# Softmax denominators from GpSimd's sums of two key tiles, expert values turned by transfers, and layer statistics moved behind the last maxima

## The diff under test

Three things change, in both feed-forward stages.

- Denominators: per group GpSimd adds the two key tiles of PT into PTsum (two buffers); TensorE multiplies the columns of ones with PTsum, in half as many matmuls, in a step of its own ("sums") one group later, for the last group behind vmix3. Exp waits for the sums before it overwrites a slot of PT. ScalarE's copy of den moves from the last values step to the last sums step.
- Projections: the transpose on VectorE goes. SyncE issues 16 transfers, one per row tile and expert, each of 128 rows of 64 floats, from pv to pvT; the zero rows of pvT are set once. pv loses its zero column.
- Statistics: "stats" moves from behind vmix1 to behind the last sums, and so behind the last maxima; "normalize" goes behind "weights".

```diff
--- before.py
+++ after.py
@@ -53,21 +53,21 @@
 
 NG, GH = 4, 4
 BETWEEN = {0: ["v", "mT1", "blocks"], 1: ["xT", "aT"], 2: ["low", "gate", "pv0"], 3: [("qk", 0), "omix1"],
-           4: [("qk", 2)], 5: [("shift", 1), ("qk", 4)], 6: [("shift", 3), ("qk", 6)], 7: [("shift", 5), ("qk", 7), "vmix0"], 8: [("shift", 7)]}
+           4: [("sums", 0), ("qk", 2)], 5: [("shift", 1), ("qk", 4)], 6: [("sums", 1), ("shift", 3), ("qk", 6)], 7: [("shift", 5), ("qk", 7), "vmix0"], 8: [("sums", 2), ("shift", 7)]}
 AFTER = {2: [("top", 0), "omix0", "pv1", ("top", 1)], 3: [("top", 2), ("qk", 1)],
          4: [("shift", 0), ("top", 3), "mix", "res", ("qk", 3)],
          5: [("shift", 2), "pvT", ("qk", 5)], 6: ["mT0", ("shift", 4)],
-         7: [("shift", 6), "vmix1", "stats"], 8: ["vmix2", "vmix3", "denT", "normalize", "weights"]}
+         7: [("shift", 6), "vmix1"], 8: ["vmix2", "vmix3", ("sums", 3), "stats", "denT", "weights", "normalize"]}
 STAGE_OF = {"denT": "attend", "weights": "attend", "blocks": "output", "aT": "output", "res": "output", "mT1": "attend", "hold": "attend", "v": "attend", "stats": "norm", "normalize": "norm"}
 STAGE_OF.update({f"omix{j}": "output" for j in range(2)})
 FFN_ORDER = [("attend", "hold")]
 for k in range(9):
     if k < 8:
         FFN_ORDER.append(("attend", ("scores", k)))
-    FFN_ORDER += [(STAGE_OF.get(what, "front"), what) for what in BETWEEN.get(k, ())]
+    FFN_ORDER += [("attend" if what[0] == "sums" else STAGE_OF.get(what, "front"), what) for what in BETWEEN.get(k, ())]
     if k and k % 2 == 0:
         FFN_ORDER.append(("attend", ("values", k // 2 - 1)))
-    FFN_ORDER += [(STAGE_OF.get(what, "front"), what) for what in AFTER.get(k, ())]
+    FFN_ORDER += [("attend" if what[0] == "sums" else STAGE_OF.get(what, "front"), what) for what in AFTER.get(k, ())]
 FFN_BANKS, side = {}, 0
 for stage, what in FFN_ORDER:
     name, c = what if isinstance(what, tuple) else (what, None)
@@ -80,7 +80,9 @@
     elif name == "scores":
         FFN_BANKS[what] = [(f"ST{c}{t}", 4 + t) for t in range(NT)]
     elif name == "values":
-        FFN_BANKS[what] = [(f"at{c}", 6)] + ([("den", 7)] if c == 0 else [])
+        FFN_BANKS[what] = [(f"at{c}", 6)]
+    elif what == ("sums", 0):
+        FFN_BANKS[what] = [("den", 7)]
 
 
 def ffn_jobs(stages):
@@ -249,7 +251,7 @@
         mask_of = [sb(f"mask{k}", [P, NT, 2, H, E]) for k in range(2)]
         mix = sb("mix", [P, H, NT, E, 2])
         mixT = sb("mixT", [P, H, NL])
-        pv = sb("pv", [P, NT, E, 2, DH])
+        pv = sb("pv", [P, NT, E, DH])
         pvT = sb("pvT", [P, NL, DH])
         vm = sb("vm", [P, DH, NL])
         v = sb("v", [P, DH, NT * H])
@@ -258,6 +260,7 @@
         nmT = sb("nmT", [NPAIR // 2, 2, 2, L], F32R)
         PT = sb("PT", [P, 8, NT, L])
         attn = sb("attn", [P, 2080])
+        PTsum = sb("PTsum", [P, 2, GH, L])
         den = sb("den", [P, L])
         rden = sb("rden", [P, NT * H])
         maskw = sb("maskw", [P, E, NT * H])
@@ -365,12 +368,15 @@
         egate_ready = sem("egate_ready")
         mixT_ready = sem("mixT_ready")
         bdv_ready = sem("bdv_ready")
-        pvT_ready = sem("pvT_ready")
+        pvT_in = sem("pvT_in")
+        vmix_done = sem("vmix_done")
         qkhi_ready = sem("qkhi_ready")
         v_ready = sem("v_ready")
         maskT_ready = sem("maskT_ready")
         maskP_in = sem("maskP_in")
         den_ready = sem("den_ready")
+        PTsum_ready = sem("PTsum_ready")
+        sums_done = sem("sums_done")
         bdo_ready = sem("bdo_ready")
         aT_ready = sem("aT_ready")
         masks_done = sem("masks_done")
@@ -531,6 +537,13 @@
                                 sp.wait_ge(bdo_ready, 4 * n)
                             for j in range(GH):
                                 sp.dma_start(maskP[32 * j:32 * j + 32, :, :], maskT[j::GH, :, :]).then_inc(maskP_in, 16)
+                        elif front is not None and what == "pvT":
+                            n = front + phase * B
+                            all_moved(sp, jobs, ("pv0", "pv1"), i)
+                            if n:
+                                sp.wait_ge(vmix_done, n)
+                            for n_e in range(NT * E):
+                                sp.dma_start(pvT[2 * n_e::32, :, :], pv[:, n_e // E, n_e % E, :]).then_inc(pvT_in, 16)
                         elif (what == "mT0" and front is not None) or (what == "mT1" and attend is not None):
                             half = int(what[2])
                             moved(sp, jobs, what, i)
@@ -559,7 +572,7 @@
             def constants():
                 for e in range(E):
                     pool.memset(tie[:, e:e + 1], float(E - e)).then_inc(const_done, 1)
-                pool.memset(pv[:, :, :, :, :], 0.0).then_inc(const_done, 1)
+                pool.memset(pvT[:, :, :], 0.0).then_inc(const_done, 1)
                 pool.memset(mix[:, :, :, :, :], 0.0).then_inc(const_done, 1)
                 step.link(pool.memset(ones[:, :, :], 0.0))
                 for g in range(NG):
@@ -650,6 +663,19 @@
                             pool.sem_inc(keys_free, 1)
                             pool.tensor_copy(keyh[:, :], xTh[:, :])
                             pool.tensor_copy(keyl[:, :], xTl[:, :]).then_inc(keys_held, 1)
+                        elif attend is not None and what[0] == "values":
+                            g, n = what[1], attend + phase * B
+                            for t in range(NT):
+                                moved(pool, jobs, f"ST{2 * g + 1}{t}", i)
+                            if g >= 2:
+                                pool.wait_ge(sums_done, 3 * n + g - 1)
+                            elif n and g == 0:
+                                pool.wait_ge(sums_done, 3 * n)
+                            elif n:
+                                pool.wait_ge(den_ready, n)
+                            slot = GH * g % 8
+                            pool.tensor_tensor(PTsum[:, g % 2, :, :], PT[:, slot:slot + GH, 0, :], PT[:, slot:slot + GH, 1, :],
+                                               ALU.add).then_inc(PTsum_ready, 1)
                         elif norm is not None and what == "stats":
                             pool.wait_ge(var_ready, norm + (2 * phase * B + 1))
                             pool.tensor_tensor(rstd[:, :], vare[:, :], neg_half16[:, 0:NT], ALU.pow).then_inc(rstd_ready, 1)
@@ -888,11 +914,6 @@
                         step.link(last)
                         dve.transpose(mixT[:, :, :], mix[:, :, :, :, :].rearrange("p h n e x -> p h (n e x)")).then_inc(mixT_ready, 1)
 
-                    def values_turned():
-                        all_moved(dve, jobs, ("pv0", "pv1"), i)
-                        dve.transpose(pvT[:, :, :].rearrange("p l d -> p d l"),
-                                      pv[:, :, :, :, :].rearrange("p n e x d -> p d (n e x)")).then_inc(pvT_ready, 1)
-
                     def low_part(c):
                         b = jobs.bank(f"qk{c}")
                         dve.wait_ge(qkhi_ready, NPAIR * n + (c + 1))
@@ -914,8 +935,6 @@
                             top_two(c)
                         elif what == "mix":
                             value_mix()
-                        elif what == "pvT":
-                            values_turned()
                         elif name == "qk":
                             low_part(c)
                         elif name == "shift":
@@ -1014,6 +1033,9 @@
                     def probabilities(c):
                         if c >= 4:
                             filled(act, jobs, f"at{c // 2 - 2}", i)
+                            act.wait_ge(PTsum_ready, NG * (attend + phase * B) + (c // 2 - 1))
+                        elif attend + phase * B:
+                            act.wait_ge(PTsum_ready, NG * (attend + phase * B))
                         slot = 2 * c % 8
                         for t in range(NT):
                             act.activation(PT[:, slot:slot + 2, t, :], read(f"ST{c}{t}")[:, :].rearrange("p (a i) -> p a i", a=2),
@@ -1025,15 +1047,13 @@
                             last = act.activation(attnT[:, half, :, :].rearrange("p l (q n g) -> p n q l g", q=NQ, n=NT)[:, :, :, :, g],
                                                   o[:, L * half:L * half + L].rearrange("p (n q l) -> p n q l", n=NT, q=NQ), ACT.Copy)
                         last.then_inc(freeing(f"at{g}"), 1)
-                        if g == NG - 1:
-                            act.activation(den[:, :], read("den")[:, 0:L], ACT.Copy).then_inc(den_ready, 1)
 
                     def high_part(c):
                         act.activation(qkh[:, c, :, :], read(f"qk{c}")[:, :].rearrange("p (a t) -> p a t", a=2),
                                        ACT.Copy).then_inc(qkhi_ready, 1)
 
                     def expert_values(t):
-                        act.activation(pv[:, t, :, 0, :], read(f"pv{t}")[:, :].rearrange("p (e d) -> p e d", d=DH),
```

(24 more changed lines are left out.)

## What the kernel has to compute

```python
x = x + 0.5 * ffn(layernorm(x), Wq, Wk, Wv, Ws, Wd, Wo)
x = x + deltanet(layernorm(x), ...)          # chunks of 64, four heads
x = x + 0.5 * ffn(layernorm(x), Wq, Wk, Wv, Ws, Wd, Wo)

def ffn(x, Wq, Wk, Wv, Ws, Wd, Wo):          # H, DH, E, K = 16, 64, 8, 2
    q = einsum('btc,hdc->bhtd', x, Wq)
    k = einsum('btc,hdc->bhtd', x, Wk)
    w, sel = top_k(einsum('btc,hec->bthe', x, Ws), K)
    mix_v = einsum('bthk,bthke->bthe', sigmoid(w), one_hot(sel, E))
    proj_v = einsum('btc,edc->bted', x, Wv)  # the "projections" pv
    v = einsum('bthe,bted->bhtd', mix_v, proj_v)
    probs = softmax(einsum('bhid,bhjd->bhij', q * DH ** -0.5, k), axis=-1)
    attn = einsum('bhij,bhjd->bihd', probs, v)
    _, sel_o = top_k(einsum('btc,hec->bthe', x, Wd), K)
    mask_o = one_hot(sel_o, E).sum(axis=3)
    return einsum('bthe,bthd,efd->bthf', mask_o, attn, Wo).sum(axis=2)
```

## The kernel as it stood

| what | value |
|---|---|
| time, median of 3 runs | 1162.32 us (1161.11 to 1172.2) |
| the profiled execution's own time, and its span | 1166.23 us, 1164.2 us |
| mean granted TensorE clock | 0.931 of full speed |
| busy: TensorE / VectorE / ScalarE / GpSimd | 1026.5 / 792.9 / 542.2 / 268.1 us |
| in 250 to 350 us (first attention stage): TensorE, VectorE, ScalarE, GpSimd | 94.97, 81.66, 56.03, 27.38 us of 100, granted clock 1.00 |
| chain that ended last, by engine | PE 60%, DVE 26%, issue 5%, ACT 5%, POOL 3% |
| of it by line: DVE negm L905, DVE pvT L893, PE L1248 | 7%, 6%, 3% |
| SyncE's queue | 15600 packets, 6.06 MB, 2.1% of 16 engines' span |
| transfers within a turn, issue to landing | qkh<-nmT 2.0 KB: 1.7 us; maskP<-maskT 32.0 KB: 1.8 us |
| ScalarE, mean: vm from PSUM 128x512, attn from PSUM 128x256 | 598 ns (150 to 420 us), 656 ns |

### Its profile

How to read it: one execution, slowest core, us unless ns; L and a number is a source line. 1 busy time by engine, 2 the same in 40 slices (tenths; PEclk the granted TensorE clock), 3 DMA queues, 4 the chain that set the end, 5 groups by cost and what they waited for, 6 DMA issues and landing times.

```text
span 1164.2 us, 31884 instructions
## 1 busy us (share of the span) xinstructions
PE 1026.5 (88%) x13722; PEld 817.0 (70%) x13722; DVE 792.9 (68%) x1463; ACT 542.2 (47%) x1104; POOL 268.1 (23%) x271
## 2 busy tenths in 40 slices
PE   4698999999999976799999988788999999999994
PEld 3577777777777754677777776566777777777774
DVE  4768878788787743556555556468788887888721
ACT  2255564655646542333322333144656556465552
POOL 7102322223212222111101111111224212242211
PEclk8699999999999995988888988789999999999996
DMA  4000000000000000000000000000000000000001
GB/s 105 1 2 7 2 7 2 6 6 2 7 2 6 7 4 3 2 3 3 3 2 3 3 3 2 2 2 1 7 5 4 7 2 6 3 5 7 2 7 41
DMA packets 16553, 8.49 MB, mean 7 GB/s; under 512 B 7072, under 2 KB 16416, under 8 KB 16416
## 3 DMA queue, kind: packets, MB, share of 16 engines
q1 hardware_dynamic: 15600, 6.06, 2.1%
q10 hardware_dynamic: 816, 0.39, 0.1%
HBM read 3.04 MB, written 1.05 MB: 4 GB/s over the span
## 4 chain that ended last, share of the span: by engine, by line
PE 60%; DVE 26%; issue 5%; ACT 5%; POOL 3%; DMA 0%; SPq 0%; POOLq 0%; DVEq 0%; ACTq 0%
PE bank L1398 9%; PE bank L1243 8%; DVE negm L905 7%; DVE pvT L893 6%; PE bank L1287 6%; PE bank L1220 4%; PE bank L1229 3%; DVE qkl L899 3%; PE bank L1248 3%; PE bank L1231 3%; PE bank L1230 3%; POOL vm L635 2%; ACT yT L1089 2%; PE bank L1211 2%; PE bank L1304 2%
## 5 line engine op out<-in xcount | busy, mean ns | idle before, releaser
L905 DVE TENSOR_REDUCE negm<-bank 128x2 f32<-128x512 f32 x256 | 164.9, 688 | 47.4 <-PE bank L1220 47.3
L1019 ACT ACTIVATE PT<-bank 128x512 f32<-128x512 f32 x256 | 151.7, 600 | 38.2 <-PE bank L1231 29.5
L660 POOL TENSOR_TENSOR bdv<-mixT,own_half 128x512 f32<-128x512 f32 x64 | 84.5, 1355 | 245.4 <-DVE mixT L889 245.4
L1032 ACT ACTIVATE qkh<-bank 128x512 fp32r<-128x512 f32 x128 | 76.8, 600 | 137.5 <-PE bank L1213 135.6
L667 POOL TENSOR_TENSOR bdo<-maskP,own 128x512 f32<-128x512 f32 x64 | 98.8, 1575 | 179.3 <-DMA maskP<-maskT 179.3
L1243 PE MATMUL bank<-PT,v 128*32 128x256 f32 x2048 | 127.5, 389 | 1.6 <-ACT PT L1019 1.6
L899 DVE TENSOR_TENSOR qkl<-bank,qkh 128x512 fp32r<-128x512 f32 x128 | 88.4, 690 | 52.8 <-ACT qkh L1032 52.4
L1025 ACT ACTIVATE attn<-bank 128x256 f32<-128x256 f32 x128 | 70.0, 656 | 95.3 <-PE bank L1243 95.3
L1229 PE MATMUL bank<-qkh,keyh 128*128 128x512 f32 x256 | 111.7, 436 | 1.1 <-issue 0.6
L1243 PEld LDWEIGHTS bank<-PT,v 128*32 128x32 f32 x2048 | 89.9, 167 | 31.0 <-issue 15.2
L1220 PE MATMUL bank<-xTh,qkh 128*128 128x256 f32 x512 | 96.3, 305 | 14.3 <-DVE negm L905 13.8
(11 more groups left out here) (215 smaller groups left out, 1920.6 us busy)
## 6 DMA issues: line engine op xcount, KB each, us to landing
qkh<-nmT SPq DMA_DIRECT2D x128, 2.0 KB, 1.7
maskP<-maskT SPq DMA_DIRECT2D x64, 32.0 KB, 1.8
x<-L_attn_hidden_states SPq DMA_DIRECT2D x1, 896.0 KB, 9.1
out<-x SPq DMA_DIRECT2D x1, 896.0 KB, 4.8
bdv<-L_ffn_Wq SPq DMA_DIRECT2D x1, 512.0 KB, 5.4
bdv<-L_ffn_Wk SPq DMA_DIRECT2D x1, 512.0 KB, 7.0
bdv<-L_ffn_Wv ACTq DMA_DIRECT2D x1, 256.0 KB, 5.4
bdv<-L_ffn_Wo SPq DMA_DIRECT2D x1, 256.0 KB, 7.5
```

The lines of the kernel that those rows point to most:

```text
L905: dve.tensor_reduce(negm[:, :, h], bank[b][:, :].rearrange("p (n j) -> p n j", n=NT), X, ALU.max, negate=True).then_inc(free[b], 1)
L1019: act.activation(PT[:, slot:slot + 2, t, :], read(f"ST{c}{t}")[:, :].rearrange("p (a i) -> p a i", a=2), ACT.Exp, scale=DH ** -0.5).then_i ...
```

## Expected

TensorE was taken to bound the attention stages, busy about 95 of 100 us. Gains of 28 us (matmuls) and 23 us (waits), minus 13 us (exposed batch end), made 38 us, less about 2 us at the start: 1126 us, range 1104 to 1150.

## Measured

The edit cost 0.51% of the run time.

The kernel after takes 1171.17 us (median; 1162.37 to 1177.97), the kernel before, beside it, 1165.36 us: ratio 1.0051, 95% interval 1.0027 to 1.0076. It is slower by half a per cent where 1126 us was forecast. One execution, of 1149.19 us with the kernel without sums, was in a slower state of the chip and is in no ratio.

A forecast was written before the change was run, and what follows sets the result against it.

The forecast's parts named there:

- The transpose of the projections leaves VectorE, and TensorE's wait for the last maxima (1.4 us a batch) vanishes.: Attention stages: without the 4.5 us transpose, this wait and some of that for qkl go, 23 us over sixteen batches.
- the forecast's worst case: Transfers pv to pvT: serialised at 1.8 us each they take 29 us, losing 4 us a batch, about 1185 us; slower 0.07.
- Half of the denominator matmuls are worth 1.7 us a batch.: TensorE, attention stages: sixteen matmuls of 0.86 us leave the chain four times a batch; 28 us over sixteen batches.
- Copying the denominators last costs 0.8 us a batch.: End of each batch: ScalarE's vmix eviction (0.6 us) and denominator copy (some 0.4 us) are exposed; 13 us lost in all.
- GpSimd is a quarter busy, so its 11 us of sums a batch cost nothing: GpSimd, each batch: four added sums of about 2.7 us each, 11 us, on an engine a quarter busy; no loss counted.
- The 4.5 us that leave VectorE bring it forward.: VectorE, each batch: running 4.5 us earlier removes the maxima wait and some of the qkl wait, 23 us over sixteen batches.
- The rival that normalize, now behind weights, lengthens VectorE's run: Follow-up rival, VectorE from denominators to qkl: normalize's place adds 0.65 us; put ahead again, about 1140 us; no chance given.

## Review

### Why the prediction was wrong: the sums on GpSimd hold VectorE up

It forecast 1126 us, a gain of 38 us; measured was 1171.17 against 1165.36 us, ratio 1.0051 (1.0027 to 1.0076).

The main cause is that GpSimd's sum for the first group of heads runs beside VectorE's gdif operation in the search for the two largest gates, and holds it up. gdif took 0.69 us before and 2.74 us after, and ended 0.55 us after the sum, from which it needs nothing. It stands ahead of the first qkl (the subtraction by which VectorE empties the bank that TensorE wants for its next projection); that wait of TensorE grew from 0.4 to 2.0 us a turn. With only this one sum cut to an eighth of its columns gdif took 0.83 us, the wait was 0.4 us again and the time 1145.38 us, ratio 0.982. With all sums taken out the ratio was 0.979, with the sums as the only change 1.023.

The steps of the prediction, one by one:

- *The transpose of the projections leaves VectorE, and TensorE's wait for the last maxima (1.4 us a batch) vanishes.* Right. With the transfers alone a steady turn, from one copy of the denominators to the next, fell from 48.6 to 47.1 us, 18 us in the twelve of them, and the time to 1129.86 us, ratio 0.970; 13 us of that lie between the two stages and aren't put down to the change. The transfers cost nothing that a wait of TensorE shows: they don't follow each other at the 1.8 us each of the forecast's worst case, since in the kernel after SyncE issued a turn's sixteen in 9.3 us from 268.15 us on, and the first product that reads them began at 295.01 us.
- *Half of the denominator matmuls are worth 1.7 us a batch.* Mis-sized, by a factor of about three. The chain has 0.57 us for the halved group where it had 0.86, so 1.2 us a batch at most. Beside the transfers alone (47.08 us a turn in the mean of twelve), the kernel with the one sum cut short (47.16 us) pays the 0.6 us wait for the copy of the denominators and loses only 0.08: the halved matmuls bring 0.5 us (an estimate from these turns). That a step of its own costs the matmuls around it something is argued from the steps from one to the next: the last matmul of the values group is followed after 0.31 us instead of 0.20.
- *Copying the denominators last costs 0.8 us a batch.* Right: TensorE waits 0.6 us for the copy, in every turn. So the matmuls saved and the copy exposed cancel, and the sums had nothing to win here even without the collision.
- *GpSimd is a quarter busy, so its 11 us of sums a batch cost nothing (they have no term in the sum).* This step failed. The sums took what was forecast (2.6 us each), and GpSimd had the time; but its busy share says nothing of what its operations do to VectorE. The profile before already showed the effect: beside GpSimd's bdo operations (the block operands spread from maskP) gsel took 1.75 us and gdif of L867 1.16 us, where operations of the same shape took 0.69 us without GpSimd beside them. The forecast didn't compare these rows (timelines of GpSimd, then VectorE, of the kernel before):

```profile
261.73 6.44 POOL L667 TENSOR_TENSOR bdo<-maskP,own 128x512 f32<-128x512 f32 x4 [8.49 <-DMA maskP<-maskT]
...
264.01 1.16 DVE L867 TENSOR_TENSOR gdif<-gate,gmax 128x512 f32<-128x512 f32 x1
265.20 1.75 DVE L868 SCALAR_TENSOR_TENSOR gsel<-gdif,tie 128x512 f32<-128x512 f32 x1
266.99 0.69 DVE L870 TENSOR_REDUCE grank<-gsel 128x64 f32<-128x512 f32 x1
...
272.06 0.69 DVE L875 TENSOR_TENSOR gdif<-gdif,gmax 128x512 f32<-128x512 f32 x1
272.79 0.69 DVE L876 SCALAR_TENSOR_TENSOR gsel<-gdif,tie 128x512 f32<-128x512 f32 x1
```

- *The 4.5 us that leave VectorE bring it forward.* Only where it was behind. Each turn its run starts anew when the transposed denominators arrive; before the change it waited 3 us for them (18.1 us in six turns), after it 3.4 (20.4 in six). From there to qkl it had 1.29 us to spare before. After, TensorE reaches its wait 14.0 us behind the arrival of the denominators instead of 14.7, because the first group's denominator matmuls now stand behind that wait; so only about 0.6 us were left to spare, and the sum took 2.05. The difference is the 1.5 us that the wait grew.

The clock came on top. TensorE's granted clock was 1.00 throughout the steady turns before. After, six of twelve turns have a stretch at the lower level (1.2 GHz) soon after the wait for qkl, and take 50.1 us instead of 48.65: 1.5 us each, 9 us together. In the four kernels with the wait back at 0.4 us the steady turns ran without it. That the longer wait brings the dip is argued from this and not shown by itself.

The sum for a steady turn: 48.6 us before; 1.5 less by the transfers; 1.5 more by the wait for qkl (9.7 instead of 2.0 us in five turns); some 0.1 by the sums steps and the copy: 48.7 us, measured 48.65. Without the dips the kernel would stand about where it was (an estimate from this sum); with them it is slower.

The rival that normalize, now behind weights, lengthens VectorE's run is refuted: put ahead again, the kernel took 1167.57 us, ratio 1.005, and VectorE's run from the reciprocal of the denominators to qkl was 15.23 us as before the swap. What stays open: between the transfers alone and the kernel without sums (0.970 and 0.979, with intervals that overlap) the steady turns are alike. Of the 15.6 us between the two profiled spans 11.3 lie between the two stages, where the mean granted clock was 0.91 and 0.86 (450 to 760 us); no run shows what sets it there.

### What to carry to other kernels

Work moved to an idle GpSimd isn't free for VectorE: look up which two-input VectorE operations already run long beside GpSimd (here 1.75 us instead of 0.69), and whether one of them stands ahead of what TensorE waits for. Taking work off an engine shortens only the stretch between two points where that engine waits for others. When several parts are changed together, run each alone: here one part took 1.5 us off each steady turn of 48.6, and another put 1.8 us or more on it.

### What the runs showed of the hardware

- A VectorE operation with two inputs in SBUF doesn't run slowly beside GpSimd's sum, it waits for its end: gdif ended 0.55 us after the sum in the kernel after (270.70, 271.25 us), and likewise with normalize put first (272.38, 272.94), with the sums alone (227.75, 228.30) and with the short sum (217.09, 217.64). In the kernel before, the three two-input operations of 128x512 beside bdo ended 0.55 us after the second, third and fourth of the four bdo operations (264.62 and 265.17, 266.40 and 266.95, 268.17 and 268.72 us): one gets through between two of GpSimd's. grank, a reduction with one input, kept its 0.69 us beside bdo. The Trainium skill, "SBUF — State Buffer", section "Who interferes with whom", says that a VectorE instruction with two SBUF inputs contends with a GpSimd instruction that reads SBUF, because the second input comes through the read interface that the two share, that the shared pair is an exclusive lock, and that the order of issue decides who blocks. The trace agrees: gdif, begun 0.63 us after the sum, took 2.74 us instead of 0.69.
- GpSimd waits too, when such an operation of VectorE is under way as a sum begins: the sum begun at 267.88 us, while a gsel ran until 268.47, took 2.82 us, and the sums later in the turn 2.40 and 2.38. With ("top", 1) moved behind the first qkl, nothing of the kind was under way as the first two sums began; both took 2.4 us, and the gsel that began within the second waited alone (2.08 us).
- A wait of TensorE of 2 us, five times as long as before, was followed by a lower granted clock (0.57 of full speed from 223 to 227 us) in half of the steady turns and not in the others; no run shows what decides it.
